# A Fourier kernel of two layers: another order in the tail of x, layer 1 with its weights as the moving operand, and unread matmuls between the units of coefficients

### What is the reference?

```python
# x: (8, 32, 512, 512) f32, one image of 32 channels for each core
x = x + L0(gn(x), coeff_real, coeff_imag, proj)   # 32 x 32 lowest modes
x = x + L1(gn(x), w1_real, w1_imag, w2_real, w2_imag)   # 12 x 12 modes, low and high rows

def gn(v, G=16, eps=1e-5):          # two channels in a group
    g = v.reshape(B, G, C // G, H, W)
    return ((g - mean(g)) / sqrt(var(g) + eps)).reshape(v.shape)

def L0(x, coeff_real, coeff_imag, proj):
    Wc = einsum('or,rijc->oijc', proj, coeff_real) + 1j * einsum('or,rijc->oijc', proj, coeff_imag)
    x_ft = rfftn(x, axes=(-2, -1))
    out_ft[:, :, :32, :32] = einsum('bcij,oijc->boij', x_ft[:, :, :32, :32], Wc)
    return irfftn(out_ft, s=(H, W))

def L1(x, w1, w2):                  # complex weights
    x_ft = rfft2(x)
    out_ft[:, :, :12, :12] = einsum('bixy,ioxy->boxy', x_ft[:, :, :12, :12], w1)
    out_ft[:, :, -12:, :12] = einsum('bixy,ioxy->boxy', x_ft[:, :, -12:, :12], w2)
    return irfft2(out_ft, s=(H, W))
```

### What was edited?

Five things are altered. At the end of x, the last pair's row transform and transposes are put ahead of the steps of the pair before, the three `take` groups get a bank each, `moments` comes ahead of the last one, and VectorE turns half of the first unit of coefficients before the means and the other units after the spectra. Behind each unit of mixing but the last, TensorE runs one matmul (two behind the seventh) of 128x512 elements into a bank that nobody reads from it. Layer 1 has the weights as moving operand, 24 matmuls of 192 columns in place of 144 of 4 columns; its results lie channel by frequency, so VectorE transposes each third in blocks and ScalarE copies it in order. The inverse's input for layer 0 is made in other portions. The two kinds of reloads that waited for layer 1 wait for its third part.

```diff
...
-        taken = [m0, m1]
+        taken = [m0, m1, t1]
...
-        inv0 = [pa[:, 0:512], pb[:, 0:512]]
+        inv0 = [(0, pa, 0, 3), (3, pb, 0, 4), (7, pb, 512, 1)]
...
-        o1p = m1
-        o1t = pa
+
+        o1p = [m1[:, :], t1[:, :], pa[:, 0:512]]
...
-                    sp.wait_ge(s_l1, 1)
+                    sp.wait_ge(s_l1, 3)
                 else:
-                    sp.wait_ge(s_o1t, 1)
+                    sp.wait_ge(s_o1t, 3)
...
+            def keep_busy(n):
+
+                for _ in range(n):
+                    nc.tensor.matmul(fa[0], con("ident"), const[:, 1024:1536], start=True, stop=True)
+
...
-            def layer1():
-                pe.wait_ge(s_w1, 4 * 16)
-                pe.wait_ge(s_prod, 2)
-                for yq in range(3):
-                    for m in range(K1):
-                        for j in range(4):
-                            kx = 4 * yq + j
-                            last = nc.tensor.matmul(o1p[32 * j:32 * j + 32, 48 * yq + 4 * m:48 * yq + 4 * m + 4],
-                                                    w1_of(0, P, [[K1 * K1, C]], K1 * m + kx),
-                                                    const[:, 48 * kx + 4 * m:48 * kx + 4 * m + 4],
-                                                    start=True, stop=True)
+            def layer1(yq):
+
+
+                for half in range(2):
+                    for j in range(4):
+                        kx, col = 4 * yq + j, 192 * half
+                        last = nc.tensor.matmul(o1p[yq][32 * j:32 * j + 32, col:col + 192],
+                                                const[:, 48 * kx + 24 * half:48 * kx + 24 * half + 32],
+                                                w1_of(0, P, [[K1, 6], [K1 * K1, C]], 6 * K1 * half + kx),
+                                                start=(half == 0), stop=True, skip_group_check=True)
...
 
-            def inverse_input1():
-                pe.wait_ge(s_o1, 1)
-                for yq in range(3):
-                    last = nc.tensor.matmul(pa[64:64 + L1_ROWS, 512 + P * yq:512 + P * yq + P],
-                                            o1[:, 48 * yq:48 * yq + 48], con("ident"), start=True, stop=True)
-                last.then_inc(s_o1t, 1)
+            def inverse_input1(yq):
+                pe.wait_ge(s_o1, yq + 1)
+                nc.tensor.matmul(pa[64:64 + L1_ROWS, 512 + P * yq:512 + P * yq + P], o1[:, 48 * yq:48 * yq + 48],
+                                 con("ident"), start=True, stop=True).then_inc(s_o1t, 1)
...
@@ -676,16 +683,16 @@
                 if s == HALF + 1:
                     take(0)
             turn_rows(NP - 2)
+            last_row_transform(NP - 1, 0)
+            last_row_transform(NP - 1, 1)
             col_transform(NP - 2)
-            last_row_transform(NP - 1)
+            turn_rows(NP - 1)
             take(1, (0,))
-            turn_rows(NP - 1)
+            col_transform(NP - 1)
             take(1, (1,))
-            col_transform(NP - 1)
+            moments()
             take(2)
-            moments()
             own_spectra()
-            own_input1()
             for g in range(NB // 2):
                 for f in range(2):
                     if (g, f) == (3, 1):
@@ -694,20 +701,28 @@
                         totals(0)
                     for b in (2 * g, 2 * g + 1):
                         mix(b, f)
+                    if (g, f) != (3, 1):
+                        keep_busy(2 if (g, f) == (3, 0) else 1)
                 if g == 0:
+                    own_input1()
                     own_energy()
                 if g == 2:
                     pe.wait_ge(s_ym, 8)
                     added_spectra(0, 4)
             pe.wait_ge(s_ym, 16)
+            inverse_input0(0)
             added_spectra(6, 8)
-            inverse_input0(range(0, 4))
+            added_input1(0)
             totals(1)
-            inverse_input0(range(4, 6))
-            added_input1()
-            inverse_input0(range(6, 8))
-            layer1()
-            inverse_input1()
+            added_input1(1)
+            inverse_input0(1)
+            inverse_input0(2)
+            pe.wait_ge(s_w1, 4 * 16)
+            pe.wait_ge(s_prod, 2)
+            for yq in range(3):
+                layer1(yq)
+            for yq in range(3):
+                inverse_input1(yq)
             inverse_rows(0)
             inverse_rows(1)
             for q in range(C):
...
             copy_cols(s - 1)
+            copy_rows(s)
             copy_halves(s - 1)
-            copy_rows(s)
-            copy_spectra(1)
             copy_cols(s)
             copy_halves(s)
+            copy_spectra(1)
             copy_spectra(2)
-            act.wait_ge(s_rs, 3)
-            act.wait_ge(s_xt, 1)
             act.wait_ge(s_rs, 3)
             act.wait_ge(s_xt, 1)
...
+            for yq in range(3):
+                act.wait_ge(s_o1w, yq + 1)
+                tile, at = o1w[yq]
+                copy(o1[:, 48 * yq:48 * yq + 48], view(tile, at, [[192, 2], [36, 6], [1, 4]])).then_inc(s_o1, 1)
...
             last_squares(NP - 1)
             wide_squares()
-            turn_w0(0)
-            turn_w0(1)
+            turn_w0(0, (0,))
             wide_means()
+            turn_w0(0, (1,))
             variance()
             spectra_by_channel()
+            turn_w0(1)
             turn_w0(2)
             turn_w0(3)
             turn_w0(4)
@@ -970,9 +990,11 @@
             dve.wait_ge(s_cih, 1)
             nc.vector.tensor_tensor(ci_lo[:, :], junk_d[:, :], ci_hi[:, :].bitcast(FP32), ALU.subtract)\
                 .then_inc(s_cil, 1)
-            dve.wait_ge(s_l1, 1)
-            nc.vector.tensor_copy(o1[:, :], o1p[:, 0:144]).then_inc(s_o1, 1)
-            dve.wait_ge(s_o1t, 1)
+            for yq in range(3):
+                dve.wait_ge(s_l1, yq + 1)
+                tile, at = o1w[yq]
+                nc.vector.transpose(tile[:, at:at + 384], o1p[yq][:, 0:384]).then_inc(s_o1w, 1)
+            dve.wait_ge(s_o1t, 3)
...
```

More of the change, by code:

```diff
@@ L246, in two_layers @@
         proj_in = ym[:, 0:C]
+        o1w = [(turn, 0), (turn, 512), (ym, 0)]
         sq_wide, dc_wide = ym[:, 0:P], ym[:, P:2 * P]
@@ L356, in two_layers @@
         s_l1 = sem("s_l1")
+        s_o1w = sem("s_o1w")
         s_o1 = sem("s_o1")
@@ L473, in row_transform, with last_row_transform @@
                     last.then_inc(s_fa, 1)
[L475 to L483, removed]
+            def last_row_transform(s, half):
+                if half == 0:
+                    pe.wait_ge(s_rows, s - 1)
+                    pe.wait_ge(*loaded(2 * s))
+                pe.wait_ge(*loaded(2 * s + 1, half=half))
+                for j in (2 * half, 2 * half + 1):
+                    for i in range(2):
+                        last = row_part(s, i, j)
+                if half:
+                    last.then_inc(s_fa, 1)
             def turn_rows(s):
@@ L511, in turn_proj @@
                 last.then_inc(s_turned_proj, 1)
+            def keep_busy(n):
+                for _ in range(n):
+                    nc.tensor.matmul(fa[0], con("ident"), const[:, 1024:1536], start=True, stop=True)
             def take(g, parts=(0, 1)):
                 p0, n = TAKES[g], TAKES[g + 1] - TAKES[g]
-                bank, at = taken[p0 // HALF], K0 * p0
-                col = 2 * K0 * (p0 % HALF)
+                bank, at = taken[g], K0 * p0
                 if 0 in parts:
                     pe.wait_ge(s_z, p0 + n)
-                    if g == 2:
-                        pe.wait_ge(s_spec, 2)
                     for i in range(2):
-                        dst = view(bank, col + K0 * i, [[2 * K0, n], [1, K0]])
+                        dst = view(bank, K0 * i, [[2 * K0, n], [1, K0]])
                         nc.tensor.matmul(dst, con(f"take_c{i}"), zall[:, at:at + K0 * n],
-                                         start=(p0 % HALF == 0 and i == 0), stop=False, skip_group_check=True)
+                                         start=(i == 0), stop=False, skip_group_check=True)
                 if 1 in parts:
                     for i in range(2):
-                        dst = view(bank, col + K0 * i, [[2 * K0, n], [1, K0]])
+                        dst = view(bank, K0 * i, [[2 * K0, n], [1, K0]])
                         at_sin = NP * K0 + at
@@ L531, in take @@
                                          stop=False, skip_group_check=True)
-                    nc.tensor.matmul(view(bank, col, [[2 * K0, n], [K0, 2]]), con("center"),
+                    nc.tensor.matmul(view(bank, 0, [[2 * K0, n], [K0, 2]]), con("center"),
                                      view(zall, at, [[K0, n], [0, 2]]), start=False, stop=True,
@@ L595, in added_spectra, with added_input1 @@
                                      start=False, stop=True, skip_group_check=True).then_inc(s_sx, 1)
[L597 to L604, removed]
-            def inverse_input0(part):
-                for k in part:
```

(34 more changed lines are left out.)

### What does the profiler show before the change?

One profiled execution on the slowest core, in us unless ns is written; L12 is line 12 of the kernel. 1 busy time (PEld: TensorE's weight loads), 2 busy tenths in 40 slices (PEclk: granted clock), 3 DMA queues, 4 the chain that ended last, 5 costly groups with the idle time before them and its releaser, 6 DMA issues.

```text
span 309.6 us, 4277 instructions; the slowest of 8 cores (301.0 to 309.6 us)
## 1 busy us (share of the span) xinstructions
PE 237.1 (77%) x1620; PEld 128.4 (41%) x1620; DVE 171.4 (55%) x270; ACT 99.7 (32%) x207; POOL 19.5 (6%) x43
## 2 busy tenths in 40 slices
PE   0459988888999893975794499999999999995000
PEld 0113443334543453853474345554555545543000
DVE  0314334433453654846610159999999999998000
ACT  1234666555675522584411012112121121210000
POOL 0000000000000000688000000000000000000000
PEclk9989999999999997585555579999999999999555
DMA  6999999999999999679997299999999999999992
GB/s 162 310 339 358 330 344 338 341 339 349 346 327 326 314 253 249 166 169 237 229 237 322 91 379 225 312 313 313 341 363 399 351 349 356 346 344 355 352 394 123
DMA packets 13892, 93.59 MB, mean 302 GB/s; under 512 B 1968, under 2 KB 2096, under 8 KB 3248
## 3 DMA queue, kind: packets, MB, share of 16 engines
q1 hardware_dynamic: 8976, 59.77, 61.6%
q10 hardware_dynamic: 4896, 33.56, 32.0%
HBM read 59.76 MB, written 33.55 MB: 301 GB/s over the span
## 4 chain that ended last, share of the span: by engine, by line
DMA 24%; issue 19%; DVE 18%; PE 16%; SPq 14%; ACT 1%; DVEq 0%; ACTq 0%
DVE xres L989 15%; DMA xres<-in_x_dram 11%; SPq L411 11%; DMA xres<-n_L_conv_coeff_imag_dram 9%; PE pa L460 4%; DMA xres<-n_L_conv_coeff_real_dram 3%; SPq L393 2%; PE m L627 2%; PE pb L649 1%; DVE xres L922 1%; PE m L546 1%; DVE gs L981 1%; PE pb L500 1%; PE pb L572 1%; PE pa L608 1%
## 5 line engine op out<-in xcount | busy, mean ns | idle before, releaser
L460 PE MATMUL pa<-xres,const 128*64 128x512 f32 x256 | 65.8, 640 | 22.5 <-DMA xres<-in_x_dram 22.5
L870 DVE SCALAR_TENSOR_TENSOR junk_d<-xres 128x1024 bf16<-128x1024 f32 x34 | 41.7, 1225 | 70.0 <-DMA xres<-in_x_dram 69.4
L721 ACT ACTIVATE gs<-pb 128x512 fp32r<-128x512 f32 x32 | 19.4, 607 | 97.4 <-PE m L664 30.5
L649 PE MATMUL pb<-spec,zall 112*32 112x512 f32 x256 | 37.4, 660 | 0.7 <-issue 0.7
L460 PEld LDWEIGHTS pa<-xres,const 128*64 128x64 f32 x256 | 17.7, 144 | 48.5 <-issue 48.2
L730 ACT ACTIVATE junk_a<-xres 128x1024 bf16<-128x1024 f32 x30 | 31.6, 1054 | 7.0 <-DMA xres<-in_x_dram 6.5
L989 DVE TENSOR_TENSOR xres<-t,xres 128x512 f32<-128x512 f32 x42 | 26.9, 683 | 1.7 <-PE t L664 1.4
L922 DVE STREAM_TRANSPOSE xres<-xres 128x1024 f32<-128x1024 f32 x16 | 18.9, 1221 | 15.7 <-DMA xres<-n_L_conv_coeff_imag_dram 11.1
L989 DVE TENSOR_TENSOR xres<-m,xres 128x512 f32<-128x512 f32 x42 | 26.9, 682 | 0.3
L989 DVE TENSOR_TENSOR xres<-pa,xres 128x512 f32<-128x512 f32 x40 | 25.6, 682 | 0.3
L981 DVE TENSOR_TENSOR gs<-pb,gs 64x512 fp32r<-64x512 f32 x32 | 22.2, 695 | 3.7 <-ACT gs L721 2.8
(11 more groups left out here) (110 smaller groups left out, 206.5 us busy)
## 6 DMA issues: line engine op xcount, KB each, us to landing
xres<-in_x_dram SPq DMA_DIRECT2D x43, 1024.0 KB, 31.9
out_dram<-xres ACTq DMA_DIRECT2D x29, 1024.0 KB, 26.7
xres<-n_L_conv_coeff_real_dram SPq DMA_DIRECT2D x16, 256.0 KB, 24.1
xres<-n_L_conv_coeff_imag_dram SPq DMA_DIRECT2D x16, 256.0 KB, 16.8
out_dram<-xres ACTq DMA_DIRECT2D x4, 512.0 KB, 5.1
xres<-in_L_conv_w_real_dram SPq DMA_DIRECT2D x2, 576.0 KB, 15.8
xres<-in_L_conv_w_imag_dram SPq DMA_DIRECT2D x2, 576.0 KB, 18.5
xres<-in_x_dram SPq DMA_DIRECT2D x2, 512.0 KB, 32.4
```

What stands on the lines that cost most here:

```text
L460: return nc.tensor.matmul(fa[s % 2][64 * i:64 * i + 64, :], con("row_dft", 64 * j, 64), xres[:, at:at + W], start=(j == 0), stop=(j == NJ ...
L649: last = nc.tensor.matmul(g_rows[q % 2][32 * t:32 * t + 32, :], lhs, row_inv[0:INV_K, H * (t % 2):H * (t % 2) + H], start=True, stop=True)
L721: return nc.scalar.activation(dst, src, ACT.Copy, scale=scale)
L870: nc.vector.scalar_tensor_tensor(junk_d[:, :].bitcast(BF16), xs, 1.0, xs, ALU.mult, ALU.mult, accum_out=sq[:, col:col + 1]).then_inc(s_sqd, 1)
```

### How long did it take before?

| | before |
|---|---|
| time, median of 3 (range) | 308.38 us (307.43 to 310.88) |
| the profiled execution's own time | 311.67 us |
| span of its slowest core (all: 301.0 to 309.6) | 309.6 us |
| busy: TensorE (PE), VectorE (DVE), ScalarE (ACT) | 237.1, 171.4, 99.7 us |
| HBM read, written | 59.76 MB, 33.55 MB |

### What happened to the run time?

Faster: a run takes 2.9% less time than it did.

| | before | after |
|---|---|---|
| time, median (range; 4 runs each, side by side) | 309.38 us (307.43 to 310.88) | 300.42 us (299.93 to 301.85) |
| the profiled execution's own time | 311.67 us | 301.85 us |
| span of its slowest core (of the fastest) | 309.6 us (301.0) | 299.8 us (291.2) |
| busy on that core: PE, DVE, ACT | 237.1, 171.4, 99.7 us | 246.0, 172.6, 100.6 us |

The ratio is 0.9707, with a 95% interval of 0.9666 to 0.9748. The change takes off 9.0 us. The times of all kernels here are medians over all their executions; only the kernel with the old layer 1 put back has one in the chip's slower state among them (309.54 us of eight), and the median of its other seven is 305.89 us in place of 306.01 us.

The account below looks back on a forecast made before the run. The prediction took the DMA engines to bound the kernel: 308.4 us less 10.6 us of idle DMA time, with about 0.3 us kept for what does not close, gives 298 us, range 294 to 302.5 us.

Parts of the forecast that it names:

- The end is set by the DMA engines, so the time falls by the idle time that is removed: Whole kernel: only stores run at the end, traffic is unchanged, so removing 10.6 us of idle DMA time shortens it.
- Together 10.6 us of idle time, of which 0.3 us stay: DMA idle 2.6 and 1.6 us in 128 to 136, 2.5 and 3.9 us in 163 to 175; about 0.3 us stays.
- Layer 1 occupies TensorE for 12 us with small matmuls at the half clock: Layer 1, 163 to 175 us: small half-clock matmuls hold up x's reloads; shortening it saves 7 us or more.
- The new layer 1 takes 4.1 us, and the steps behind it give back 1 us: Layer 1: 24 matmuls of 192 columns take 4.1 us; added transposes and copies cost about 1 us of the saving.
- the fear that its strided operand would run slowly: Strongest contrary case: layer 1's strided operand is slow, unread matmuls delay mixing, both gaps stay, 310 us; no separate chance given.
- Mixing should start some 5 us earlier and close most of the first gap: End of x: the new order removes a coefficient wait and two transposes before mixing, which starts some 5 us earlier.
- the first gap: Idle DMA time before later coefficients are fetched: 2.6 us in 128 to 132 and 1.6 us in 132 to 136.
- The unread matmuls: I count zero: Mixing: eight unread matmuls fall mostly into coefficient waits; may raise the clock or cost 1 to 2 us; counted as zero.

### Why was the prediction right, and which step was wrong?

The forecast was 298 us with a range of 294 to 302.5 us, and the time was 300.42 us beside 309.38 us before: 9.0 us less, where 10.4 us were forecast.

**The main cause.** Layer 1's 144 matmuls of 4 columns were 24 matmuls of 192 columns after the change, and the layer took 4.3 us in place of 10.4 us in the mean of the cores (11.9 us on core 2, the slowest), so the reloads of x that wait for it were issued before the DMA engines ran dry. With the new layer 1 as the only change, the kernel before went from 310.07 to 302.98 us; with the old layer 1 put back alone, the changed kernel went from 300.42 to 306.01 us. Of the 9.0 us, 5.6 to 7.1 us are layer 1's. The rest came with the other changes together, of which the new order of the tail of x is 1.7 us by the medians, a size that the intervals do not separate from none.

**"The end is set by the DMA engines, so the time falls by the idle time that is removed": held.** The idle time from 108 to 184 us fell from 10.0 to 1.8 us in the mean of the cores (8.2 us), and the time by 9.0 us. The sharpest test was layer 1 with 12 columns in place of 192: it took 3.4 us less, almost no idle time was left to be won, and the time stayed at 300.85 us.

**"Together 10.6 us of idle time, of which 0.3 us stay": mis-sized.** The 10.6 us were read on one core, which was the one with the most idle time (12.8 us over the whole middle, against 7.6 to 11.6 us on the others; the mean is 10.0 us). And 1.8 us stayed in the profiled execution, not 0.3 us: 0.8 us behind layer 1, and 1.0 us near 130 us, most of it on cores 6 and 7. These two had a granted clock of 0.81 from 40 to 110 us, the row transform's matmuls took 725 ns on core 6 in place of 633 ns before, and mixing started at about 128 us on them and at 121 to 123 us on the other six. The three executions without such a low clock were no faster than 299.93 us, so this is not why 298 us was missed. On the other six cores the idle time fell from 10.1 to 1.0 us, and these 9 us are what the time shows. Of the 2.4 us between forecast and time, 1.4 us are this smaller fall, and 1.0 us is that the kernel before took 309.38 us beside the changed one and not 308.4 us.

**"Layer 1 occupies TensorE for 12 us with small matmuls at the half clock": the size was that of one core, the cause was wrong.** The clock was indeed at half, but the 288 records of these matmuls were busy for only 5.0 us. The rest was two stops, of 3.97 and 2.95 us on core 2 and of 1.33 to 4.31 us over the cores, 256 instructions apart, at the same record on every core; with other code ahead they moved from record 136 to 121. In three kernels (the one before, the changed one with the old layer 1, the changed one with the old matmuls added) there are 47 such stops, and each ends 2.35 to 2.7 us after the start of a packet of the instruction queue; where one such packet started early enough, the stop was missing. So the layer was bound by the loading of its code: 128 records with their 128 weight loads use up a block of 256 instructions in about 2.1 us. The same 144 matmuls added to the changed kernel, for nobody to read, brought two stops back (3.20 and 1.73 us) and made 309.75 us.

**"The new layer 1 takes 4.1 us, and the steps behind it give back 1 us": the first held partly by luck, the second did not come.** The 4.1 us were scaled from mixing's matmuls at the half clock, and the layer took 4.3 us. But it took 4.3 us at the full clock too (core 2), where mixing's matmuls scale to 2.1 us: the fear that its strided operand would run slowly was true there. The block transposes and copies gave nothing back: from the end of layer 1 to the first matmul of the inverse row transform it was 2.6 us before and 2.1 us after on core 2, and the reloads were issued within 0.1 us of the layer's end in both. What layer 1 saved was 6.1 us in the mean of the cores, where 7 us or more had been forecast.

**"Mixing should start some 5 us earlier and close most of the first gap": held where the clock was full.** On the six cores other than 6 and 7 the spectra were turned at 118.6 us in the mean, against 123.2 us before, mixing started at 121.5 us in place of 127.6 us, and the idle time from 108 to 148 us was 0 to 1.0 us. But the order of the tail did less of it than the forecast gave it: with the old order back alone the early idle time was 0.8 us, not the 2.9 us of the kernel before; a likely reason is that the matmuls of layer 1's own input had also left the place ahead of mixing. The time was 302.16 us, a difference from 300.42 us that the intervals do not separate.

**"The unread matmuls: I count zero": held.** They did raise the clock during mixing (a mean granted clock of 0.90 from 128 to 152 us, against 0.66 without them), and leaving them out gave 301.20 us, a difference that the intervals do not separate. What they make faster then waited for layer 1's weights, 0.7 to 3.3 us on five of the eight cores.

**What stays open.** The packet itself takes 0.9 to 1.3 us of the 2.35 to 2.7 us until TensorE goes on, on idle DMA engines too; the runs do not show what the rest is, nor what sets when the packet starts. The loading of code was not varied by itself, only the number and place of the instructions. The new order of the tail, the other place of the matmuls of layer 1's own input and the unread matmuls share what layer 1 does not explain, and the runs do not divide it among them.

### What carries over to other kernels?

Where a stream of loads or stores sets the end, add up the idle DMA time in the middle of the kernel on all cores, and judge each change by what it fills; once it is filled, a shorter chain of compute buys nothing. And before many small matmuls are charged to the clock, compare their busy time with the time from the first to the last, and look into the gaps: if a gap waits for nothing and ends at a fixed distance behind the start of a packet of the instruction queue (2.35 to 2.7 us here), the cure is fewer instructions, for example by making the long operand the moving one.

### What did the runs show of the hardware that I had not expected?

- TensorE ran out of code. 288 matmul records, each with a weight load and about 17 ns for the two, were stopped each 256 instructions, for 1.33 to 4.31 us on the eight cores of the kernel before. The packet with the next code had started 2.35 to 2.7 us before the end of each stop.
- The new layer 1 did not go faster at the full clock. On core 2, with PEclk at 1.00, its thirds began 1.33 us apart, and with it near 0.50 on core 1 (0.53 over two thirds) 1.38 us. Mixing at the full clock (core 6, 145.8 us) began two groups of four matmuls of 128 contiguous columns 0.46 us apart, which scales to 0.7 us for a third. The new layer's moving operand has steps of 12 and 144 elements; that these set its pace was not tried.
- The granted clock was 0.81 on cores 6 and 7 of the changed kernel's profile from 40 to 110 us, and 0.98 on cores 4 and 5, which share their die. The Trainium skill, "TensorE: Matmul & The Clock Gate", Part 1, names a peak-current limiter that takes the whole die to 13/16, 81.2%. The level agrees; that the whole die goes to it does not, since two of its four cores stayed at or near the full clock.
